# ScalarE's order of work in the convolution, relu and leaky step over three banks at once, and one list tile moved in the routing

### What does this kernel compute?

```python
def _L0_conv_ref(x, bias, up_filter, down_filter):
    y = _upfirdn2d_sep(x, up_filter, UP, 1, PADDING, float(UP * UP))
    y = y + bias[None, :, None, None]
    y = jnp.where(y >= 0, y, y * SLOPE) * GAIN
    y = jnp.clip(y, -CLAMP, CLAMP)
    y = _upfirdn2d_sep(y, down_filter, 1, DOWN, (0, 0, 0, 0), 1.0)
    return y
...
w, idx = _gate(x2, gate_w, gate_b)
flat_e = idx.reshape(-1)
oh = (flat_e[:, None] == jnp.arange(E)[None, :]).astype(jnp.int32)
pos = (jnp.cumsum(oh, axis=0) * oh).sum(-1) - 1
x_rep = jnp.repeat(x2, K, axis=0)
xb = jnp.zeros((E, CAP, DIM), x2.dtype).at[flat_e, pos].set(x_rep, mode='drop')
h = jax.nn.silu(jnp.einsum('ecd,edm->ecm', xb, w1)) * jnp.einsum('ecd,edm->ecm', xb, w3)
yb = jnp.einsum('ecm,emd->ecd', h, w2)
...
x = x + _L0_conv_ref(_ln_c(x), L0_conv_bias, L0_conv_up_filter, L0_conv_down_filter)
t = _to_tokens(x)
t = t + _L0_ffn_ref(_ln_t(t), L0_ffn_gate_w, L0_ffn_gate_b, L0_ffn_w1, L0_ffn_w3, L0_ffn_w2)
x = _from_tokens(t, x)
```

### Which lines change?

In the convolution, ScalarE's order within an iteration becomes: `v_hi`, `w_hi`, `x_hi`, relu of k-6, `z` (hi half) of k-7, `zt` of k-8. Before it was `v_hi`, `z`, `w_hi`, `x_hi`, `zt`, relu. Relu (ACT) and the leaky step (DVE) take all three banks in one instruction each, where they took two banks and then one; PE signals `s_zmm` once per group, behind the third bank, and waits for the leaky step of the whole group before it fills any bank again. In the routing, the last of four list tiles of the batch before is multiplied behind the count matmuls and not ahead of them.

```diff
-    PARTS_Z = ((0, 2), (2, 3))
...
                 g, on = gated(k, 5)
                 if on:
                     act.wait_ge(s_vmm, g + 1)
-                    wait(act, s_zmm, 2 * (g - 1))
+                    wait(act, s_zmm, g - 1)
...
-                g, on = gated(k, 7)
-                if on:
-                    act.wait_ge(s_clip, g + 1)
-                    wait(act, s_wmm, g - 1)
-                    wait(act, s_zc, g - 1)
-                    act.activation(ZD[0][:, o].rearrange("p a b -> p (a b)"), zk[:, o], ACT.Copy).then_inc(s_zh, 1)
                 g, on = gated(k, 9)
...
+                g, on = gated(k, 6)
+                if on:
+                    act.wait_ge(s_zmm, g + 1)
+                    wait(act, s_zk, g)
+                    act.activation(zr[:], z_ps[:, :, 0:3 * UP], ACT.Relu, scale=0.2).then_inc(s_zr, 1)
+                g, on = gated(k, 7)
+                if on:
+                    act.wait_ge(s_clip, g + 1)
+                    wait(act, s_wmm, g - 1)
+                    wait(act, s_zc, g - 1)
+                    act.activation(ZD[0][:, o].rearrange("p a b -> p (a b)"), zk[:, o], ACT.Copy).then_inc(s_zh, 1)
                 g, on = gated(k, 8)
                 if on:
                     act.wait_ge(s_zl, g + 1)
                     wait(act, s_wmm, g - 1)
                     act.activation(ZT16[:, s], Z16[:, s, :, 0:CG, MAIN:UP], ACT.Copy).then_inc(s_zt, 1)
-                g, on = gated(k, 6)
-                if on:
-                    for n, (a, b) in enumerate(PARTS_Z):
-                        act.wait_ge(s_zmm, 2 * g + n + 1)
-                        wait(act, s_zk, 2 * (g - 1) + n + 1)
-                        act.activation(zr[:, a:b], z_ps[:, a:b, 0:3 * UP], ACT.Relu, scale=0.2).then_inc(s_zr, 1)
...
                     wait(dve, s_zl, g - 1)
-                    for n, (a, b) in enumerate(PARTS_Z):
-                        dve.wait_ge(s_zr, 2 * g + n + 1)
-                        dve.scalar_tensor_tensor(out=zk[:, s, a * 3 * UP:b * 3 * UP].rearrange("p (a b) -> p a b", b=3 * UP),
-                                                 in0=z_ps[:, a:b, 0:3 * UP], scalar=-CLAMP, in1=zr[:, a:b], op0=ALU.max,
-                                                 op1=ALU.min).then_inc(s_zk, 1)
+                    dve.wait_ge(s_zr, g + 1)
+                    dve.scalar_tensor_tensor(out=zk[:, s].rearrange("p (a b) -> p a b", a=3), in0=z_ps[:, :, 0:3 * UP],
+                                             scalar=-CLAMP, in1=zr[:], op0=ALU.max, op1=ALU.min).then_inc(s_zk, 1)
...
                 pe.wait_ge(s_vl, g + 1)
+                wait(pe, s_zk, g)
                 for c in range(3):
-                    if c != 1:
-                        wait(pe, s_zk, 2 * (g - 1) + c // 2 + 1)
...
-                    if c:
-                        m.then_inc(s_zmm, 1)
+                m.then_inc(s_zmm, 1)
...
                 if not isinstance(b, int) or b:
-                    for i in range(TB):
+                    for i in range(TB - 1):
                         list_tile(pe, b - 1, blk, (q - 1) % QB, i)
                 pe.wait_ge(s_dd, step(b, "mk"))
...
                 m.then_inc(s_p, 1)
+                if not isinstance(b, int) or b:
+                    list_tile(pe, b - 1, blk, (q - 1) % QB, TB - 1)
                 gate(b + 2, s)
```

More of the change, by code:

```diff
@@ L402, in lead @@
                 if on:
-                    dve.wait_ge(s_zk, 2 * g + 2)
+                    dve.wait_ge(s_zk, g + 1)
                     dve.tensor_scalar(zk[:, o], zk[:, o], CLAMP, None, ALU.min).then_inc(s_clip, 1)
```

### Where does the old version spend its time?

One profiled execution on the slowest core, in us unless ns is written; L12 is line 12 of the kernel. 1 busy time (PEld: TensorE's weight loads), 2 busy tenths in 40 slices (PEclk: granted clock), 3 DMA queues, 4 the chain that ended last, 5 costly groups with the idle time before them and its releaser, 6 DMA issues. The chain is left out here.

```text
span 6816.3 us, 181297 instructions
## 1 busy us (share of the span) xinstructions
PE 5493.3 (81%) x64000; PEld 3856.2 (57%) x64001; DVE 4595.8 (67%) x8918; ACT 3661.3 (54%) x5995; POOL 4401.2 (65%) x3124
## 2 busy tenths in 40 slices
PE   2777777777777778788765555599999999999984
PEld 2666666666666666667655555355555555555544
DVE  6888888888888888877677777455454545445531
ACT  2666666666666666667566555444444444444431
POOL 3777777777777777789633333366666666666641
PEclk9999999999999999999866666699999999999996
DMA  6323323233232323222322222388888888888868
GB/s 135 88 78 87 86 79 88 78 88 87 78 88 78 88 77 88 70 68 76 101 100 101 97 92 95 108 175 177 177 173 172 172 171 174 174 175 175 175 128 323
DMA packets 851873, 824.25 MB, mean 121 GB/s; under 512 B 570418, under 2 KB 637106, under 8 KB 851764
## 3 DMA queue, kind: packets, MB, share of 16 engines
q1 hardware_dynamic: 727840, 507.73, 25.1%
q0 software_dynamic: 122304, 314.64, 22.8%
q10 hardware_dynamic: 1620, 0.64, 0.1%
HBM read 382.47 MB, written 440.40 MB: 121 GB/s over the span
## 5 line engine op out<-in xcount | busy, mean ns | idle before, releaser
L247 POOL TENSOR_TENSOR z<-z_leaky,z 128x1242 f16<-128x1242 f32 x512 | 1263.1, 2467 | 627.1 <-ACT z L306 627.1
L1338 POOL DMA_INDIRECT tokens<-e_y,e_scatter_ids x512 | 803.2, 1569 | 628.4 <-ACT e_y L1384 511.1
L306 ACT ACTIVATE z<-z_leaky 128x1242 f16<-128x1242 f32 x512 | 634.6, 1239 | 1053.2 <-DVE z_leaky L404 1043.0
L442 PE MATMUL z_ps<-c_up_cols_hi,v_hi 128*128 128x138 f16 (+1 forms) x5120 | 941.3, 229 | 0.0
L442 PE MATMUL z_ps<-c_up_cols_lo,v_hi 128*128 128x138 f16 (+1 forms) x5120 | 928.5, 224 | 0.0
L442 PE MATMUL z_ps<-c_up_cols_hi,v_lo 128*128 128x138 f16 (+1 forms) x5120 | 928.2, 224 | 0.0
L429 DVE SCALAR_TENSOR_TENSOR z_leaky<-z_ps,z_relu 128x828 f32<-128x828 f32 (+1 forms) x1024 | 770.5, 794 | 46.0 <-ACT z_relu L328 43.8
L1451 PE MATMUL e_h_ps<-e_xt_hi,e_w_hi 128*128 128x512 f16 x2048 | 777.2, 379 | 1.0 <-DVE e_xt_lo L1404 1.0
L1451 PE MATMUL e_h_ps<-e_xt_lo,e_w_hi 128*128 128x512 f16 x2048 | 777.2, 379 | 0.0
L1451 PE MATMUL e_h_ps<-e_xt_hi,e_w_lo 128*128 128x512 f16 x2048 | 777.2, 379 | 0.0
L442 PE MATMUL w_ps<-c_down_main_hi,z 128*128 128x64 f16 x8192 | 447.3, 194 | 396.1 <-DVE w_lo L420 380.9
(11 more groups left out here) (228 smaller groups left out, 16531.2 us busy)
## 6 DMA issues: line engine op xcount, KB each, us to landing
e_w_f<-w_dram SPq DMA_DIRECT2D x192, 512.0 KB, 5.6
normed_rows<-zeros SPq DMA_DIRECT2D x132, 576.0 KB, 4.8
tokens<-zeros SPq DMA_DIRECT2D x132, 512.0 KB, 4.8
x_ring<-x_dram SPq DMA_DIRECT2D x128, 512.0 KB, 4.1
out_dram<-out_sb SPq DMA_DIRECT2D x512, 128.0 KB, 2.0
normed_rows<-r_rows SPq DMA_DIRECT2D x28, 1152.0 KB, 4.3
r_xs<-out_dram SPq DMA_DIRECT2D x31, 1024.0 KB, 5.3
tokens<-r_xt SPq DMA_DIRECT2D x28, 1024.0 KB, 6.5
```

The source lines that it names most:

```text
L247: pool.tensor_tensor(ZD[1][:, o].rearrange("p a b -> p (a b)"), zk[:, o], ZD[0][:, o].rearrange("p a b -> p (a b)"), ALU.subtract).then_in ...
L306: act.activation(ZD[0][:, o].rearrange("p a b -> p (a b)"), zk[:, o], ACT.Copy).then_inc(s_zh, 1)
L442: return pe.matmul(dst, a, b, start=first, stop=False, skip_group_check=True)
L1338: pool.indirect_dma_start(xtok, bass.IndirectOffsetOnAxis(ap=scatter_ids[:, s, t:t + 1], axis=0), yb[:, s, t], None, compute_op=ALU.add).t ...
```

### How long did it take before?

| | before |
|---|---|
| median of 3 runs | 6815.88 us (6812.35 to 6822.27) |
| profiled execution, own time | 6817.91 us |
| its span | 6816.3 us |
| PE busy | 5493.3 us (81%) |
| DVE busy | 4595.8 us (67%) |
| POOL busy | 4401.2 us (65%) |
| ACT busy | 3661.3 us (54%) |

### What was expected?

The prediction took a wait loop between ACT and DVE to bound the convolution group before, with no engine full, and one through PE and ACT after. 6816 + 445 - 165 = 7096 us; predicted 7095, range 6960 to 7200 us.

### Faster or slower?

Change in run time: +7.9%.

The changed kernel takes 7354.25 us (median of 4 runs, 7344.14 to 7363.82) against 6815.38 us before (4 runs beside them): 1.0789 times as long, 95% interval 1.077 to 1.0808, or 539 us slower. The profiled execution has a span of 7342.5 us.

A forecast was written before the change was run, and what follows sets the result against it.

The forecast's parts named there:

- The loop through TensorE: Convolution: rows down, columns down and up, then relu, z, zt run in series; 0.87 us more per group, +445 us.
- the 6.18 of the forecast: Convolution before the change: the hi half of z starts every 6.18 us, bounded by a loop between ACT and DVE.
- The 7.05 us: Convolution: forecast length of the new loop, from PE 4.3 us, relu about 1.25, z 1.24, zt 0.33, less small overlaps.
- The rows up, DVE's steps and POOL's fit inside.: Convolution: claimed that these other steps fit within the new loop of about 7.05 us; no time added for them.
- at most 196 us saved, 165 likely: Routing: DVE's 7.0 us wait per batch for the counts goes, over 28 batches; 165 taken, as another wait shows.

### Why was the prediction wrong: the direction and one loop right, the rest of the loss not seen?

The prediction was 7095 us, 6960 to 7200; measured were 7354 us. The main cause of the outcome is ScalarE's new order in the convolution. Alone it makes the kernel 7.1% slower (7305.86 against 6819.91 us). Relu, z and zt now come last in ScalarE's iteration, in this order and behind `x_hi`, and so they join two loops, that is, chains of waits that close on themselves in a later iteration and so set its length: one through TensorE in every group, one through GpSimd in every second. With `zt` put back ahead of relu the changed kernel gave back 363 us of 7354, with `x_hi` put behind `zt` 298 us. With both moves at once it gave back nothing (7377.11 us): in that trace TensorE waited 2.9 us for GpSimd's `x_lo` in every second group, and the lower clock followed. The single-piece relu and leaky step cost 162 us by themselves, the routing part gained 127 us. The three parts sum to 486 + 162 - 127 = 521 of the 539 us.

**The loop through TensorE: the rows down wait for zt, which now stands behind relu and z, 7.05 us in place of 6.18, +445 us.** Right in mechanism, too high in size. TensorE starts the rows down at 1508.68 us, 0.07 us after `zt` ends, relu follows the columns up at 1512.87, and the group takes 6.82 us where it took 6.23 on average (the 6.18 of the forecast was one group's). The 7.05 us added full durations of ScalarE's instructions, while consecutive ones start 1.1 us apart, though each lasts 1.2. This loop is worth (6.82 - 6.23) x 504 ordinary intervals = 297 us, not 445.

**"The rows up, DVE's steps and POOL's fit inside."** This is the step that failed (POOL is GpSimd). GpSimd starts its half of z only when ScalarE's half is done, and z is now last. Then it does zc and `xn` in order (2.55, 0.91 and 1.26 us), and in every second group ScalarE waits for `xn` in `x_hi`, which stands ahead of relu. That lap is 7.7 us: GpSimd's z at 1500.74, the next at 1508.47. So half of the groups take 7.8 us, not 6.8, which is (7.8 - 6.82) / 2 x 504 = 247 us. GpSimd's total work does fit inside (1342 us busy of 2000, from 1000 to 3000 us); what the forecast left out is who waits for its results, and when.

**The clock of TensorE was taken as it was.** In the kernel before it was granted at 0.99 in this stage, in the changed kernel at 0.93 between 1000 and 3000 us. In 30 of 103 intervals between 1200 and 2000 us it lay below full, and these took 8.2 to 8.6 us. Over all, the mean interval is 7.49 us where the two loops give 7.31: 0.18 x 504 = 91 us. It comes with the waits and is no cause apart from them: with `x_hi` put behind `zt` only 4 of 111 intervals had the lower clock. With both moves, 2.94 us of idle time of TensorE were followed by a clock of 0.50. The Trainium skill, TensorE: Matmul & The Clock Gate, section "HAM oscillation", describes a loop in which TensorE's wait for a DMA, of 3 to 5 us, lowers its clock in every round. The trace agrees in kind, but the waits here are shorter and for other engines, and they do not lower the clock each time: in the changed kernel TensorE idled 1.9 to 2.2 us 174 times between 1000 and 3000 us, and the lower clock followed 56 times. Which ones stays open.

**The rest.** At each of the seven image boundaries the pipeline loses 3.0 us more than before (15.84 against 12.86 us between two z on average): 21 us. With 297, 247 and 91 us this makes 656 of the 659 us that the convolution lost. The shares are estimates from the intervals; the moves, made singly, overlap in what they give back.

**In the routing: at most 196 us saved, 165 likely.** Right in mechanism, too high in size: 123 us by the traces, and the kernel before with this part alone gained 127 us. DVE's wait of 7.0 us per batch for the counts is gone completely, but DVE is now busy for 25.9 of 29.2 us (354 of 400 us), and waits for the scores, for room in `is_hi` and for the list sums show for 40.7 us over 14 batches, 2.9 us each; before, such waits took 9.7 us over 12 batches.

**What the change did gain in the convolution** is off the path: ScalarE's wait for the clip fell from 1043 to 1 us, and the time came back as waits for TensorE (702.6 us in relu) and GpSimd.

**Not the cause: DVE's clip**, although it looks it, at 1417 us busy against 661 before. DVE waited for relu before the leaky steps (544 us in all), moving `x_hi` gave 298 us back while the clip still took 2.8 us, and with ScalarE's order alone 486 us were lost with a clip of 0.81 us. It may have a share all the same, since the clip that runs late stretches GpSimd's zc from 0.47 to 0.91 us, inside the GpSimd loop: 0.44 us in every second group, up to 110 us by this estimate. No run isolated it, and the one that comes nearest speaks against a gain: with the order alone the clip ran early and zc took 0.47 us, but GpSimd's z took 3.0 in place of 2.5 us, and the long interval stayed at 7.86 us.

### What carries over to other kernels?

In a pipeline where each engine goes through a fixed order, moving an instruction to the end of the order delays everything that the other engines can start only when it is done, and through them the next iteration. Before reordering, write down for each hand-over which engine's first step needs it, walk every closed lap, those of two iterations too, and sum starts to starts. Busy totals that fit into the interval say nothing of the laps. And cutting the two longest laps found may uncover one as long, as the two moves together showed (7377 us, 6991 and 7056 us singly): judge moves together as well as alone.

### What did the runs show of the hardware that I had not expected?

- The clip on VectorE and z on GpSimd, when they overlap, put the cost on whoever comes second. The clip of 128x1242 takes 0.74 us with GpSimd idle, 0.81 us when it begins just ahead of GpSimd's z (which then takes 3.0 us instead of 2.5), and 2.7 to 2.9 us when it begins 0.3 to 0.4 us behind it. It ends about 0.7 us after GpSimd's z does, so it had hardly advanced: in the changed kernel GpSimd's z runs from 1508.47 to 1510.86 us and the clip until 1511.53.

```profile
1508.86 2.67 DVE L403 TENSOR_SCALAR z_leaky<-z_leaky 128x1242 f32<-128x1242 f32 x1
```

  The Trainium skill, SBUF — State Buffer, section "Who interferes with whom", says that VectorE, in a mode in which it uses two ports, and GpSimd exclude each other from a shared pair of ports for a whole instruction, and that the one that issued first gets it. These durations agree; the mode and the ports themselves no run shows.
- A wait of TensorE can cost more than its length: with both moves 4.9 us of its work took 6.5 us after a wait of 2.94 us, at a granted clock of 0.50 for about 3 us of them. But the length of a wait alone did not tell whether the clock would fall. Between 1000 and 3000 us it fell behind 114 of 122 waits of 2.9 to 3.0 us with both moves, behind none of 11 waits of 2.9 us with `zt` ahead of relu, and behind 58 of 146 waits of about 1 us with the one-piece steps alone.
- The cost of one-piece relu and leaky step (162 us for two saved instructions per group) showed in the groups with a low clock, with the ordinary interval unchanged at 6.2 to 6.5 us.
